# Gated cross-attention block: wait of the mixed rows, loading of the weights, place of the constants

**Profiler page.** The page is one execution under the profiler, slowest core; times in us unless marked ns, Lnnn a source line. Parts: engine busy times, 40 slices in busy tenths (PEclk is TensorE's granted clock), DMA queues, the critical chain, the costliest instruction groups (busy, mean ns, idle before and its releaser), DMA issues. The chain is left out here.

```text
span 2933.0 us, 55251 instructions
## 1 busy us (share of the span) xinstructions
PE 1475.4 (50%) x9104; PEld 937.6 (32%) x9104; DVE 2348.1 (80%) x9125; ACT 2497.3 (85%) x8774; POOL 1048.7 (36%) x1493
## 2 busy tenths in 40 slices
PE   3354454555554555554555544554536445554543
PEld 2132333333333333333333322333323323333322
DVE  1688888888888788888878888887888888888873
ACT  1698997979998899998989989899889879998892
POOL 5332332333342334433334334333334234433113
PEclk8556666666666666666656666666566666666556
DMA  4333332333332334332233433232333224332111
GB/s 70 50 48 55 55 60 49 59 64 59 63 58 52 60 61 70 63 66 49 55 65 55 70 59 59 51 59 58 67 50 59 52 50 70 63 66 41 32 32 44
DMA packets 451923, 166.71 MB, mean 57 GB/s; under 512 B 245616, under 2 KB 451440, under 8 KB 451520
## 3 DMA queue, kind: packets, MB, share of 16 engines
q1 hardware_dynamic: 451136, 162.38, 31.6%
q0 software_dynamic: 384, 0.33, 0.1%
HBM read 102.57 MB, written 59.24 MB: 55 GB/s over the span
## 5 line engine op out<-in xcount | busy, mean ns | idle before, releaser
L981 ACT ACTIVATE act_junk<-score_sb,guess 128x256 int8<-128x256 f32 x3072 | 1532.7, 528 | 59.5 <-DVEq L1251 30.2
L981 ACT ACTIVATION_READ_ACCUMULATOR act_junk<-score_sb,guess 128x1 f32 x3072 | 678.2, 221 | 0.0
L1016 ACT ACTIVATE unfit<-score_sb,thr 128x256 bf16<-128x256 f32 x1024 | 434.4, 529 | 129.9 <-DVEq L1455 129.9
L769 PE MATMUL ps_s<-ks,qs 96*128 96x256 bf16 x1024 | 239.4, 360 | 544.3 <-DVE score_sb L1189 529.6
L783 PE MATMUL ps_e<-qs,ks 99*128 99x256 bf16 x1024 | 363.3, 364 | 255.7 <-ACT unfit L1016 188.6
L1189 DVE TENSOR_SCALAR_CACHE_REDUCE score_sb<-ps_s 128x256 f32<-128x256 f32 x1024 | 399.2, 413 | 41.7 <-PE ps_s L769 34.6
L804 PE MATMUL ps_o<-pT_sb,v_aug 128*32 128x256 f32 x2048 | 301.7, 523 | 172.6 <-ACT o_sb L1032 126.7
L787 PE MATMUL ps_e<-dropb,unfit 128*128 128x128 bf16 x2048 | 365.5, 278 | 0.0
L566 POOL CAST split<-proj 128x512 bf16<-128x512 f32 x64 | 39.3, 614 | 900.3 <-ACT proj L965 833.3
L1025 ACT ACTIVATE pT_sb<-ps_e 128x512 f32<-128x512 f32 x512 | 310.8, 608 | 52.9 <-PE ps_e L787 52.5
L1328 DVE TENSOR_SCALAR_CACHE_REDUCE masked<-score_sb,following 128x256 f32<-128x256 f32 x768 | 320.2, 473 | 38.4 <-DVE following L1313 14.9
(11 more groups left out here) (179 smaller groups left out, 3472.0 us busy)
## 6 DMA issues: line engine op xcount, KB each, us to landing
rows<-q_scr SPq DMA_DIRECT2D x192, 128.0 KB, 5.0
rows<-k_scr SPq DMA_DIRECT2D x192, 128.0 KB, 4.9
o_scr<-o_sb SPq DMA_DIRECT2D x128, 128.0 KB, 2.8
q_scr<-split SPq DMA_DIRECT2D x32, 384.0 KB, 2.7
k_scr<-split SPq DMA_DIRECT2D x32, 384.0 KB, 2.7
x_in<-in_x SPq DMA_DIRECT2D x32, 256.0 KB, 2.8
ctx_sb<-in_ctx SPq DMA_DIRECT2D x32, 256.0 KB, 3.0
v_scr<-proj SPq DMA_DIRECT2D x32, 256.0 KB, 5.9
```

What stands on the lines that cost most here:

```text
L769: ins = nc.tensor.matmul(ps_s[:, n % 2, jh * TOK:(jh + 1) * TOK], qs[u][0:SPLITS, h, 8 * jh:8 * jh + 8, :].rearrange("d j t -> d (j t)"), ...
L981: ins = nc.scalar.activation(act_junk[:, t % JUNK, :], score_sb[:, slot, t, :], ACT.Sign, scale=-1.0, bias=guess[slot % 2][:, r, 0, t:t + ...
L1016: ins = nc.scalar.activation(unfit[:, n % MASKS, jh, :], score_sb[:, slot, t, :], ACT.Relu, scale=-1.0, bias=thr[:, slot, t:t + 1])
```

**Starting point.**

| quantity | value |
|---|---|
| time, median of 3 | 2934.9 us (2929.99 to 2935.6) |
| the profiled execution's own time | 2934.91 us |
| its span | 2933.0 us |
| ScalarE (ACT) busy | 2497.3 us, 85% |
| VectorE (DVE) busy | 2348.1 us, 80% |
| TensorE (PE) busy | 1475.4 us, 50% |
| GpSimd (POOL) busy | 1048.7 us, 36% |
| granted TensorE clock, mean | 0.646 |

**Task.**

```python
scores = einsum('bhqd,bhkd->bhqk', Q, K) / sqrt(16)
topk_scores, topk_idx = top_k(scores, 64)
attn = einsum('bhqk,bhqkd->bhqd', softmax(topk_scores), gather(V, topk_idx))
xattn = attn.reshape(b, s, e) @ Wo.T + bo
...
x = x + tanh(g_xattn) * xattn(_layernorm(x), ctx, ctx, Wq, bq, Wk, bk, Wv, bv, Wo, bo)
x = x + tanh(g_ffn) * ffn_fp8(_layernorm(x), kernel, input_scale, kernel_scale, bias)
```

**Patch.** Seven edits. The first store of mixed rows into `o_sb` in a batch waits for the previous batch's store to DRAM (`s_od`) instead of for the loads that follow it (`s_Om`). The four weights get a staging buffer and a semaphore each, and two PSUM banks in turn. The small vectors are loaded from SyncE's queue instead of GpSimd's. PE and GpSimd wait at the start for six constants instead of all; the others are filled behind the first normalisation, and the engines that use them wait for them later. `start_thresholds` waits for the score copies at its end instead of its start. The final thresholds are reduced straight into `thr`, without a copy, so one step fewer is counted (`FINAL` 43).

```diff
-FINAL = 44
+FINAL = 43
...
-        w_raw = score_sb[:, RING - 1, 0:EC, :]
+        w_raw = [score_sb[:, RING - 1, EC * k:EC * k + EC, :] for k in range(4)]
...
-        s_w = sem("weights_loaded")
+        s_w = [sem(f"weight_loaded{k}") for k in range(4)]
...
             for k, w in enumerate((Wq, Wk, Wv, Wo)):
-                sp.wait_ge(s_wps, at(k))
-                sp.dma_start(w_raw, w.rearrange("(c p) i -> p c i", p=P)).then_inc(s_w, 16)
+                sp.dma_start(w_raw[k], w.rearrange("(c p) i -> p c i", p=P)).then_inc(s_w[k], 16)
                 if k == 0:
                     load_front(0)
+            with nc.allow_non_contiguous_dma(reason="small vectors"):
+                for k, v in enumerate((bq, bk, bv)):
+                    sp.dma_start(b_col[:, k, :], v.rearrange("(c p) -> p c", p=P)).then_inc(s_small, 16)
...
+                sp.dma_start(fk_sb[:], fk.rearrange("(c p) n -> p c n", p=P)).then_inc(s_small, 16)
...
-            for u in range(OPS):
-                pool.wait_ge(s_id, 4 + u)
-                nc.gpsimd.memset(ks[u][SPLITS:SPLITS + PARTS], -1.0).then_inc(s_id, 1)
-            pool.wait_ge(s_id, 4 + OPS)
-            for p in range(2):
-                nc.gpsimd.memset(v_aug[p][:, :, D:2 * D], 1.0).then_inc(s_id, 1)
             nc.gpsimd.memset(half_c[:], -0.5).then_inc(s_id, 1)
-            nc.gpsimd.memset(ones_c[:], 1.0).then_inc(s_id, 1)
             nc.gpsimd.memset(ones_r[:], 1.0).then_inc(s_id, 1)
...
-            pool.wait_ge(s_id, CONSTANTS)
+            pool.wait_ge(s_id, 6)
...
             front_layernorm(0)
+            pool.wait_ge(s_xn[0], 1)
+            for u in range(OPS):
+                pool.wait_ge(s_id, 6 + u)
+                nc.gpsimd.memset(ks[u][SPLITS:SPLITS + PARTS], -1.0).then_inc(s_id, 1)
+            pool.wait_ge(s_id, 6 + OPS)
+            for p in range(2):
+                nc.gpsimd.memset(v_aug[p][:, :, D:2 * D], 1.0).then_inc(s_id, 1)
...
             split_operands(0)
...
-            pe.wait_ge(s_id, CONSTANTS)
+            pe.wait_ge(s_id, 6)
             for k in range(4):
-                pe.wait_ge(s_w, 16 * (k + 1))
-                pe.wait_ge(s_wev, at(k))
+                pe.wait_ge(s_w[k], 16)
+                pe.wait_ge(s_wev, at(k - 1))
                 for ic in range(EC):
                     for oc in range(EC):
-                        ins = nc.tensor.transpose(ps_a[:, ic * E + oc * P:ic * E + oc * P + P],
-                                                  w_raw[:, oc, ic * P:ic * P + P], ident[:])
+                        ins = nc.tensor.transpose((ps_a, ps_b)[k % 2][:, ic * E + oc * P:ic * E + oc * P + P],
+                                                  w_raw[k][:, oc, ic * P:ic * P + P], ident[:])
...
+            pe.wait_ge(s_id, CONSTANTS)
             pe.wait_ge(s_pd, 2)
             pe.wait_ge(s_pe, 4)
             key_moments(0)
...
-                nc.scalar.copy(wT[k][:].rearrange("p c e -> p (c e)"), ps_a[:]).then_inc(s_wev, 1)
+                nc.scalar.copy(wT[k][:].rearrange("p c e -> p (c e)"), (ps_a, ps_b)[k % 2][:]).then_inc(s_wev, 1)
...
             def evacuate_mixed(b, g, half):
                 if g == 0 and half == 0:
-                    act.wait_ge(s_Om, at(O_MOVES * b))
+                    act.wait_ge(s_od, at(64 * b))
...
                 sd = spread[slot % 2]
-                dve.wait_ge(s_copied, GH * i + GH)
-                carry(dve)
                 dve.wait_ge(s_ge, i + 1)
...
                 nc.vector.scalar_tensor_tensor(guess[slot % 2][:, 0, 0, :], sd[:], START, gauss_mean[:], ALU.mult, ALU.add).then_inc(s_st, 1)
+                dve.wait_ge(s_copied, GH * i + GH)
+                carry(dve)
                 dve.wait_ge(s_st, 3 * i + 3)
...
-                nc.vector.tensor_reduce(s64[:], pick[:], AX.X, ALU.add).then_inc(s_fin, 1)
+                nc.vector.tensor_reduce(thr[:, slot, :], pick[:], AX.X, ALU.add).then_inc(s_fin, 1)
...
-                nc.vector.tensor_copy(thr[:, slot, :], s64[:]).then_inc(s_fin, 1)
-                nc.vector.scalar_tensor_tensor(unsure_b[:], s65[:], 0.0, s64[:], ALU.max, ALU.is_ge).then_inc(s_flag, 1)
+                nc.vector.scalar_tensor_tensor(unsure_b[:], s65[:], 0.0, thr[:, slot, :], ALU.max, ALU.is_ge).then_inc(s_flag, 1)
```

More of the change, by code:

```diff
@@ L454, in _ @@
             for k, w in enumerate((Wq, Wk, Wv, Wo)):
-                sp.wait_ge(s_wps, at(k))
-                sp.dma_start(w_raw, w.rearrange("(c p) i -> p c i", p=P)).then_inc(s_w, 16)
+                sp.dma_start(w_raw[k], w.rearrange("(c p) i -> p c i", p=P)).then_inc(s_w[k], 16)
                 if k == 0:
                     load_front(0)
+            with nc.allow_non_contiguous_dma(reason="small vectors"):
+                for k, v in enumerate((bq, bk, bv)):
+                    sp.dma_start(b_col[:, k, :], v.rearrange("(c p) -> p c", p=P)).then_inc(s_small, 16)
+                sp.dma_start(bv_row[:], bv.rearrange("(o n) -> o n", o=1)).then_inc(s_small, 16)
+                for dst, v in ((bo_row, bo), (fb_row, fb)):
+                    sp.dma_start(dst[:], v.rearrange("(o n) -> o n", o=1).to_broadcast([P, E])).then_inc(s_small, 16)
+                for k, v in enumerate((g_x, g_f)):
+                    sp.dma_start(gates[:, k:k + 1], v.rearrange("(o n) -> o n", o=1).to_broadcast([P, 1])).then_inc(s_small, 16)
+                for k, v in enumerate((s_in, s_k)):
+                    sp.dma_start(scl[:, k:k + 1], v.rearrange("(o n) -> o n", o=1).to_broadcast([P, 1])).then_inc(s_small, 16)
+                sp.dma_start(fk_sb[:], fk.rearrange("(c p) n -> p c n", p=P)).then_inc(s_small, 16)
             load_front(1)
@@ L648, in _ @@
             front_layernorm(0)
+            pool.wait_ge(s_xn[0], 1)
[5 more added lines that the diff above has]
+                nc.gpsimd.memset(v_aug[p][:, :, D:2 * D], 1.0).then_inc(s_id, 1)
+            nc.gpsimd.memset(ones_c[:], 1.0).then_inc(s_id, 1)
+            nc.gpsimd.memset(limits[:, 0:2, :], 0.0).then_inc(s_id, 1)
+            nc.gpsimd.memset(limits[:, 2, :], (WINDOW - 1) ** 2 + 0.5).then_inc(s_id, 1)
+            for t in range(GT):
+                nc.gpsimd.memset(numbers[:, t:t + 1], float(t + 1)).then_inc(s_id, 1)
+            for r in range(WINDOW):
+                nc.gpsimd.memset(ranks[:, r:r + 1], float(TOPK - r)).then_inc(s_id, 1)
             split_operands(0)
@@ L1046, in _ @@
             act.wait_ge(s_init, 3)
-            act.wait_ge(s_id, CONSTANTS)
             for b in range(2):
@@ L1094, in batch @@
                             evacuate_ffn(b - 3)
+            act.wait_ge(s_id, CONSTANTS)
             evacuate_moments(0)
@@ L1139, in _ @@
             front_moments(0)
-            dve.wait_ge(s_id, CONSTANTS)
+            dve.wait_ge(s_id, 6)
             nc.vector.tensor_reduce(pick_dims[:], ident[:].rearrange("p (k d) -> p d k", d=D), AX.X, ALU.add).then_inc(s_pd, 1)
@@ L1506, in finish @@
                 carry(dve)
+            dve.wait_ge(s_id, CONSTANTS)
             front_moments(1)
```

**Predicted.** The prediction took ScalarE, 85% busy, to bound the loop, so its own waits and the start could be won: 18 + 38 + 8 = 64 us off 2934.9, so 2871 us, range 2848 to 2906.

**Outcome.** Run time went down by 2.3%.

| quantity | before | after |
|---|---|---|
| time, median of 4 executions each | 2933.99 us | 2865.21 us (2860.69 to 2874.11) |
| ratio, 95% interval | | 0.9771 (0.9745 to 0.9798) |
| the profiled execution's own time | 2934.91 us | 2874.11 us |
| its span | 2933.0 us | 2872.3 us |
| the same kernels measured together again | 2929.18 us | 2877.23 us, ratio 0.9814 (0.9791 to 0.9836) |

The kernel became faster by 68.8 us in the first measurement and by 52.0 and 52.2 us in the two others. The intervals of the two later ratios reach from about 45 to 61 us. The difference between the measurements is a finding of its own, told with the last experiment.

What follows compares the result with a forecast made beforehand.

Steps and rivals of the forecast that it cites:

- What bounds the loop: Loop: ScalarE bounds it, 85% busy, while VectorE spends 195.5 us waiting ahead of guess updates, mostly for ScalarE's counts.
- The start: Before the first count: weights load together, the first split starts about 18.5 us earlier, chain length kept; 18 us won.
- The mixed rows: ScalarE's once-per-batch wait for the previous mixed rows' loads, 64.5 us: nearly all goes, part comes back; 38 us won.
- The thresholds: Start of thresholds: no variance wait for VectorE's last score copy, one copy dropped; 8 of ScalarE's 30.2 us won.
- The fear that the kernel gets slower: 64.5 us return in full, small loads cancel the start's gain, VectorE runs late each batch: 2950 us; slower 0.02.

Runs made afterwards that it cites:

- the last experiment: No edit: the kernel after measured again beside the kernel before, twice, 2877.23 us (52.0 less) and 2877.95 us (52.2 less); the kernel before also profiled again, 2933.52 us.

**Why the prediction was right and where it was not.**

**The size.** 2871 us had been forecast, 64 us less, in a range of 2848 to 2906. The first measurement gave 2865.21, 68.8 less; the two later ones 52.0 and 52.2 less. All lie in the range, and the side was right. The terms did not all hold: one was 17 us too high alone, another grew in company, and that the sum came near 68.8 us is in part luck, as told below.

**What bounds the loop: right, but not the whole.** ScalarE was said to set the pace, with VectorE waiting for it. After the change ScalarE is busy for 87% instead of 85% of the span, and VectorE's waits for its counts rose from 182.0 to 207.8 us. But TensorE and VectorE stand closer behind ScalarE than the forecast held: of the 64.5 us that one wait cost, 44.1 came back as waits for them.

**The start, forecast 18 us: right in size alone, too large in company.** The forecast was that the first split of operands starts 18.5 us earlier and the chain behind it keeps its length. In the whole change the split started at 22.06 instead of 40.48 us, 18.4 earlier. With the edits of the start alone the kernel took 2914.45 us against 2932.53, 18.1 us less, but there the split started at 25.70, only 14.8 us earlier, and the lead grew behind it, to 16.4 us at the first group's thresholds and 19.7 at the last. So that this run's number agrees with 18 is in part luck. Added to the other edits the start was worth less: 52.0 us for the whole change, 39.5 without the start, measured together, so 12.5 us of gain. The lead over the kernel without the start's edits, 17.5 us at the first group's thresholds (137.14 against 154.65 us), had shrunk to 12.6 at the last (2812.08 against 2824.66). Why it grows in one pair and shrinks in the other was not settled.

**The mixed rows, forecast 38 us: the failed step is "Part comes back as waits for exponents or VectorE; I take 38 us as won".** ScalarE's first store of mixed rows in a batch now waits only for the previous store to DRAM, no longer for the loads behind it. With this wait changed alone the kernel took 2911.7 us, 20.8 us less. The wait of 64.5 us did go, but 30.5 us came back before the copy of the projected values, a wait for TensorE, and 13.6 us before the masks, as a wait for VectorE's selections. The forecast had named VectorE, but of TensorE's work only the exponents (their wait rose by 2.6 us), and not the value projection. From the exponents to the copy of the values, one batch took 6.69 us with the wait and 6.19 us without it, as TensorE's value projection ends some 6.1 us behind the exponents. That floor goes with TensorE's clock. With this wait changed alone, ScalarE's way was 6.11 to 6.19 us long in the 20 batches that had a granted clock of 0.50 there (1.2 GHz), and 4.19 to 4.29 us in four that had 0.77 to 0.78; in these four next to nothing came back. With the copy of the values moved 2.5 us later in the whole change, the kernel took 2888.43 us, 44.1 less than the kernel before instead of 52, since the waits for guesses and exponents rose instead.

**The thresholds, forecast 8 us: right alone, too small in company.** With VectorE's two edits alone (it waits later for the score copies, and drops one small copy) the kernel took 2923.29 us, 9.2 less. What the forecast left out is that the wait of the mixed rows was in the way: with VectorE's edits alone it rose from 64.5 to 86.7 us. With that wait out, the same edits were worth 18.7 us: both together won 39.5 us, the wait alone 20.8. That is 9.5 more than the sum of each alone.

**The fear that the kernel gets slower, as small loads delay the setup and all waits come back: it did not come, but one part was there, hidden.** ScalarE waited 4.11 us for the last of the eleven small loads on SyncE's queue, which had landed at 15.38 us, and the first projection was evacuated by 21.88 us instead of the 19 forecast. POOL, busy with its constants until 22.06, would not have taken it up sooner. Of ScalarE's 64.5 us 44.1 came back, and not all.

**What no step of it had: a data-dependent piece of work.** A tile whose rows stay unsure goes through a slower selection on VectorE. The profile of the first measurement has 12 such tiles, all other profiles 13. That one tile, at about 260 us, moved the rest of the trace by 10.6 us. The forecast of 64 us lies near the 68.8 of the first measurement, whose profile lacks this tile; in the two measurements whose profiles do equal work the change is worth 52 us, and 64 was 12 us too much. Its nearness to 68.8 is luck.

**Main cause of the outcome.** With equal work the change brings 52 us. The two edits of the loop gave 39.5 of them: ScalarE, the busiest engine, no longer stands for loads that it does not need (64.5 us to 1.5 us), and VectorE frees its guesses earlier (30.2 to 18.9 us). The earlier start gave the other 12.5. Of the 16.8 us more in the first measurement, the kernel after's own times make up 12.0 (2865.21 against 2877.23 us), in which the tile less, worth 8.9 us at the last group of its profile, is the likely main part; the other 4.8 are the kernel before's (2933.99 against 2929.18).

In the last batch of the kernel after, the store to `o_scr` took 2.8 us from issue to landing, and the load of `den_sb` behind it 2.9 us. A wait for the loads holds both, one for the store only the first. The Trainium skill, in "DMA: Bandwidth & Descriptors", section "Anatomy of one DMA — SWDGE (gpsimd) path", puts the fixed cost of a DMA on GpSimd's path at about 2 us whatever its size, most of it the wait until the last byte is confirmed. The transfers here, on SyncE's queue, lie on both sides of it: the 16 KB ones to `r_scr` took 1.4 us by the median, the 128 KB stores to `o_scr` 2.8 us.

**What to carry to other kernels.**

A wait that is taken out of the busiest engine is worth the distance to the next engine's end in that same stretch, not its own length: lay the other engines' work beside it, from the last common point to the next, and take the difference (6.69 - 6.19 = 0.50 us in a batch where the wait was 2.44). Where the next engine is TensorE, do it at the clock that it is granted there. Two edits that end at the same wait are not to be added: one can hide behind what the other removes, and be worth about twice as much once it is gone (18.7 against 9.2 us). Where a branch depends on data, count how often it was taken in each profile before two times are compared.

**What the runs showed that was not expected.**

- A tile selected less near 260 us, with no edit between the two executions of the kernel after: 10.6 us there, 8.9 us left at the last group. Its cause is open.
- The tail after the last group goes with TensorE's granted clock, over ten profiles with the same 156 matmuls in it: 62.6 to 63.2 us in six with a clock of 0.69 (TensorE busy for 24.0 to 24.1 us), 64.8 and 65.1 us in two with 0.63 (26.4), 66.0 us in one with 0.60 (27.9) and 69.1 us in the first profile of the kernel after, with 0.57 (30.3). In that last one eight matmuls of the mixing (L803) took up to 1.92 us, against 1.06 us in the second profile, near the ratio of the two clock levels, 1.2 and 2.4 GHz.
- While GpSimd filled `ks` at the start (until 19.52 and 19.58 us), one instruction of VectorE's setup took some 3.6 us and ended 0.1 to 0.3 us behind the fill: in the kernel after a scaling of the FFN's weights (L1169, 3.63 us, against 0.64 with the start's edits alone), with the start's edits alone `bo_row` (L1148, 3.53 us, against 0.45 in the kernel after). In the first case the projection was ready at 21.88 us, in the second at 25.54. What holds VectorE there was not tried.
